# A column inverse DFT in two 64x128 row tiles in place of four 64x64 tiles

## The edit

Each of the products with 64 output partitions (`half` 0 and 1) is joined with its neighbour into one with 128 output partitions. The moving operand, the table of weights and the PSUM bank stay as they are; 8 products for each n become 4.

```diff
--- before.py
+++ after.py
@@ -544,15 +544,14 @@
                 wait(pe, x1_done, 2 * n)
                 pe.sem_inc(idft_begun, 1)
                 for e in range(2):
-                    for half in range(2):
-                        for g in range(G):
-                            rows = slice(64 * g, 64 * g + 64)
-                            at = P * (2 * part + e) + 64 * half
-                            bank = ps[g][64 * half:64 * half + 64, :].rearrange("p (b h e c) -> p b h e c", b=BG, h=CH, e=2)
-                            ins = nc.tensor.matmul(bank[:, :, :, e, :], idft_w[rows, at:at + 64],
-                                                   Vc[v % 2][rows, :, row:row + CH, :], start=True, stop=True)
-                            if e == 1 and half == 1:
-                                ins.then_inc(y_done, 1)
+                    for g in range(G):
+                        rows = slice(64 * g, 64 * g + 64)
+                        at = P * (2 * part + e)
+                        bank = ps[g][:, :].rearrange("p (b h e c) -> p b h e c", b=BG, h=CH, e=2)
+                        ins = nc.tensor.matmul(bank[:, :, :, e, :], idft_w[rows, at:at + P],
+                                               Vc[v % 2][rows, :, row:row + CH, :], start=True, stop=True)
+                        if e == 1:
+                            ins.then_inc(y_done, 1)
 
 
             def transpose_x1(n):
```

## The computation

```python
def layer0(x, W):
    xf = jnp.fft.rfft2(_gn(x), axes=(1, 2))
    out_low = jnp.einsum('bxyc,xycd->bxyd', xf[:, :32, :32, :], W)
    out_f = pad(out_low)                                   # zeros elsewhere
    return x + jnp.fft.irfft2(out_f, s=(512, 512), axes=(1, 2))

def layer1(x, w, b):
    def step(carry, row):
        r = relu(conv_row(row + carry) + b)                # 5 taps, 32 -> 32 channels
        return r, r
    # scan over the 512 rows of _gn(x)
    return x + scan(step, zeros, rows)
```

## Where the time went without the edit

| what | value |
|---|---|
| median of 3 runs | 3435.81 us (3432.73 to 3441.59) |
| profiled execution | 3434.97 us |
| span of its profile | 3433.1 us |
| PE busy | 3216.9 us (94%) |
| PEld (weight loads) busy | 1662.8 us (48%) |
| DVE busy | 2486.1 us (72%) |
| ACT busy | 2009.8 us (59%) |
| mean granted clock of TensorE | 0.972 |

### One profiled run, no edit

How to read it: one execution, slowest core, us unless ns; L and a number is a source line. 1 busy time by engine, 2 the same in 40 slices (tenths; PEclk the granted TensorE clock), 3 DMA queues, 4 the chain that set the end, 5 groups by cost and what they waited for, 6 DMA issues and landing times.

```text
span 3433.1 us, 104625 instructions
## 1 busy us (share of the span) xinstructions
PE 3216.9 (94%) x43798; PEld 1662.8 (48%) x43798; DVE 2486.1 (72%) x4701; ACT 2009.8 (59%) x3988; POOL 55.1 (2%) x100
## 2 busy tenths in 40 slices
PE   6999999954699999999999999999999999999998
PEld 2333333333455555555555555555555555555554
DVE  4666566613488877877777878878888788888887
ACT  5666666613466665666665666656666566666665
POOL 1000000000000000000000000000000000000000
PEclk9999999966899999999999999999999999999999
DMA  9999999838788888887888888888888988888886
GB/s 403 420 409 404 408 408 404 347 60 209 217 227 229 233 229 253 240 229 220 219 258 232 231 228 232 241 248 229 236 230 234 269 234 233 234 234 227 238 239 179
DMA packets 1201373, 897.41 MB, mean 261 GB/s; under 512 B 73744, under 2 KB 1157136, under 8 KB 1168016
## 3 DMA queue, kind: packets, MB, share of 16 engines
q1 hardware_dynamic: 1195152, 885.40, 84.2%
q0 software_dynamic: 3504, 4.81, 0.5%
q10 hardware_dynamic: 2256, 0.52, 0.1%
HBM read 584.43 MB, written 306.18 MB: 259 GB/s over the span
## 4 chain that ended last, share of the span: by engine, by line
PE 85%; DMA 10%; issue 2%; DVE 1%; SPq 1%; ACT 0%; ACTq 0%; DVEq 0%
PE ps L593 38%; PE ps L552 15%; PE ps L619 9%; PE ps L420 9%; DMA arena<-in_x_dram 8%; PE ps L572 7%; PE ps L443 2%; PE ps L507 2%; DMA row_spectra<-arena 1%; PE ps L431 1%; PE ps L493 1%; SPq L293 1%; DMA arena<-modes_out 0%; DMA modes_out<-arena 0%; DVE arena L780 0%
## 5 line engine op out<-in xcount | busy, mean ns | idle before, releaser
L593 PE MATMUL ps<-arena,conv_w 64*64 64x512 f32 x12288 | 1440.3, 591 | 15.8 <-issue 15.7
L695 ACT ACTIVATE arena<-ps,bias 128x512 f32<-128x512 f32 x1024 | 703.4, 689 | 940.3 <-PE ps L593 883.9
L915 DVE SCALAR_TENSOR_TENSOR arena<-ps,neg_bias,arena 128x512 f32<-128x512 f32 x1022 | 767.3, 751 | 472.1 <-PE ps L593 417.5
L593 PEld LDWEIGHTS ps<-arena,conv_w 64*64 64x64 f32 x12288 | 501.0, 133 | 618.6 <-issue 558.7
L927 DVE TENSOR_TENSOR arena<-ps,arena 128x512 f32<-128x512 f32 x1024 | 655.1, 681 | 15.9 <-PE ps L619 15.8
L552 PE MATMUL ps<-arena,tables 64*64 64x256 f32 x8192 | 564.0, 390 | 18.2 <-DVE arena L905 14.1
L655 ACT ACTIVATE arena<-arena 128x512 f32<-128x512 f32 x640 | 408.4, 644 | 249.2 <-DMA arena<-in_x_dram 249.2
L619 PEld LDWEIGHTS ps<-tables,arena 64*128 64x128 f32 x8192 | 336.5, 138 | 425.0 <-issue 425.0
L420 PE MATMUL ps<-arena,tables 128*64 128x512 f32 x2048 | 484.4, 612 | 56.4 <-DMA arena<-in_x_dram 56.3
L712 ACT ACTIVATE arena<-ps,norm 128x256 f32<-128x256 f32 x1024 | 493.5, 569 | 1.0 <-PE ps L572 0.9
L619 PE MATMUL ps<-tables,arena 64*128 64x64 f32 x8192 | 450.0, 229 | 7.9 <-issue 6.0
(11 more groups left out here) (68 smaller groups left out, 848.8 us busy)
## 6 DMA issues: line engine op xcount, KB each, us to landing
arena<-in_x_dram SPq DMA_DIRECT2D x256, 1024.0 KB, 16.1
arena<-in_x_dram SPq DMA_DIRECT2D x512, 512.0 KB, 6.6
out_dram<-arena SPq DMA_DIRECT2D x256, 512.0 KB, 6.3
out_dram<-arena SPq DMA_DIRECT2D x512, 256.0 KB, 3.9
row_spectra<-arena SPq DMA_DIRECT2D x16, 2048.0 KB, 14.7
arena<-row_spectra SPq DMA_DIRECT2D x64, 512.0 KB, 3.9
arena<-modes_out SPq DMA_DIRECT2D x40, 128.0 KB, 11.7
arena<-in_L_conv_W_dram SPq DMA_DIRECT2D x128, 32.0 KB, 2.0
```

Of the source, the lines that this page charges most:

```text
L593: last = nc.tensor.matmul(ps[4 + g][to:to + 64, :], conv[rows, m, :], moving(g, m)[rows], start=(m == 0), stop=(m == 2))
L695: nc.scalar.activation(r[g][t % 2], ps[4 + g][:, :], ACT.Relu, bias=bias[:, 0:1]).then_inc(r_done, 1)
L915: nc.vector.scalar_tensor_tensor(u[g][:, :, :, 1:P + 1], ps[4 + g][:, :].rearrange("p (a q j) -> p a q j", a=2, q=2), neg_bias[:, 0:1], gx ...
```

## A guess before measuring

TensorE was taken to bound the scan. Inverse DFT at 0.88 us and convolution at 2.73 us left the row within 0.02 us, 10 us either way, with a gain up to 31 us possible: 3431 us, range 3400 to 3458.

## Measured

Change in run time: -0.44%.

The changed kernel took 3422.67 us (median of 5 runs, 3418.09 to 3425.62) against 3435.81 us (3432.73 to 3441.75): ratio 0.9956, 95% interval 0.9941 to 0.9972. It is faster by 13 us, within the range that was given, though what was forecast was a gain of 5 us, with no change as likely as a gain. The two profiled executions differ by less, 3434.97 against 3425.62 us (the slowest of the five), and what follows accounts for most of those 9 us.

What follows compares the result with a forecast made beforehand.

Steps and rivals of the forecast that it cites:

- TensorE sets the pace of the scan: In the scan TensorE is the limit, 4.74 us a row; DVE and ACT have slack, so only its own time counts.
- Its chain runs from product to product with no wait behind another engine: TensorE's chain in the scan: a row is the sum of its five groups, 4.74 us, without waits behind other engines.
- Joining the products removes no streaming: Column inverse DFT: 16 records in four tiles and 8 in two both stream 0.86 us; 1.02 us was measured before.
- The switch of tile shape moves from the front of the inverse DFT to its back: The 64x64 to 64x128 switch, 0.16 to 0.18 us, moves ahead of the convolution and is not removed; convolution 2.73 us.
- The inverse DFT falls to 0.88 us, so the row stays within 0.02 us: Scan row: inverse DFT about 0.88 us, convolution 2.73, row within some 0.02 us of before, 10 us either way.
- Halving the weight loads and products is worth nothing, as they are hidden: Column inverse DFT: halving instructions removes no streaming, and the weight loads' 265 us are hidden behind products.
- The slower side: the inverse DFT keeps its 0.16 us and the convolution pays 0.14 more, 3508 us: Scan row: inverse DFT keeps 0.16 us from filling long products behind short; convolution's switch adds 72 us; chance of slower 0.24.

Runs made afterwards that it cites:

- light form: The kernel before with the scan's x loads but for the first image, and the result's stores but for one image, left out: 3367.92 us, ratio 0.9809.

## Review

### Why the prediction was right in its range and what it missed

The main cause of the measured gain is that TensorE no longer stands still for late blocks of its own instructions. These come by DMA, 16,384 bytes or 256 instructions at a time. In the kernel before, each of the ten places in the scan where the array stood over 1 us for no semaphore lies at the first instruction of a block, 1.2 to 1.6 us after its landing. Counting a block as late when its first instruction runs within 1.6 us of its landing, 46 of 298 were late, and TensorE's idle time marked issue was 23.5 us; in the changed kernel none of 269 was, and it was 2.5 us. What long rows took beyond the usual summed to 58.6 us before, 39 us of it in rows with a late block, and 23.4 us after, nearly all around waits for x. With most of the scan's loads and stores left out, so that the DMA engines were busy 0.19 of the time and not 0.84, these waits all but vanished in both kernels (0.9 us and none) and the change was a loss: 3367.92 us before, 3392.14 us after.

Point by point:

- **TensorE sets the pace of the scan.** Right. With the traffic gone TensorE was busy 2444 of 2445 us.
- **"Its chain runs from product to product with no wait behind another engine."** This step failed. It was read from one quiet stretch of a few rows and taken for all 512. There are four waits behind VectorE (9.3 us), and what the sum left out altogether are waits behind no engine. The page had named them: the convolution's products stood 15.7 us behind "issue" before the change. The waits over the whole scan would have shown 23.5 us at five lines.
- **Joining the products removes no streaming.** The group's time fits it: 8 records of 256 columns in two tiles stream for 4 x 256 x 0.84 ns = 0.86 us, as 16 in four tiles do (0.84 ns a column is what products of the first stage took, 8 of 512 columns in 3.43 us with one tile at work), and the group took 0.92 us after 1.02.
- **The switch of tile shape moves from the front of the inverse DFT to its back.** Right: the convolution rose by 0.16 us (2.58 to 2.74; 2.73 was said), with nothing else in it changed. The page "TensorEngine Tiling (Array Packing)" of the Trainium skill, section "Tiling Modes", has the rule that a change of the tiling mode drains TensorE; the trace agrees with it: the weight loads of the convolution began 0.21 us ahead of its first product before and not ahead of it after. The change ahead of the convolution costs 0.16 us, and the one behind it about 0.14 (0.39 us for eight transposes that take 0.25 later in the row).
- **The inverse DFT falls to 0.88 us, so the row stays within 0.02 us.** The term was mis-sized: it measured 0.92 us, and the row grew by 0.058 us, 28 us over 479 usual rows. Given as twice the number of products in the same tiles, the group took 0.95 us, so about half of the 0.06 us that remain above the streaming is paid once a group.
- **Halving the weight loads and products is worth nothing, as they are hidden.** In the array, right. But each is also an instruction to be fetched: 90,806 fell to 82,614, and 354 blocks to 322. That price was not in the sum.
- **The slower side: the inverse DFT keeps its 0.16 us and the convolution pays 0.14 more, 3508 us.** The convolution's part came, with 0.16 us. The inverse DFT's did not: it fell by 0.10 us.

So the forecast time was near by luck. The usual rows, put at 10 us either way, cost +28 us, and a term that was not in the sum, the long rows, gave -35 us. In the profiled pair the two nearly cancel.

Which side of the change keeps the blocks in time is only partly settled. It isn't the slower row: with 4 of 32 channels left out of half of the inverse DFT the changed kernel ran at 4.75 us a row and had 4 late blocks of 271, in 3402.71 us. It isn't the number of instructions alone: with as many as before, new tiles and 4.76 us a row, 15 of 300 were late, against 46 of 298 with the old tiles at 4.74 us. Between 4 and 15 lies what the number may do: a block of 256 instructions lasts 9.0 us in place of 8.1. Between 15 and 46 lies what the tiles or the order of the stream may do: the packets start 3.0 us after the block ahead was begun in place of 3.6. Each is one profiled execution, and they come from more than one chip. And with half of one group of transposes left out, kernels with rows of 4.57 us had 138 late blocks of 231 in the old tiles and with rows of 4.63 us 93 of 221 in the new, though the DMA engines were busy only 0.73 and 0.78 of the time. A fetch starts later where there is data to move, but what sets by how much stays open.

### What to carry to other kernels

When TensorE is the limit and the DMA engines are busy most of the time (0.84 here), look at idle time marked issue over the whole stage, and count TensorE's instructions beside its columns. A standstill in the middle of a group with no semaphore may be a block of instructions that came late; the packets of the instruction queue show whether it is. To price a change in such a kernel, take apart the usual row and the long rows, since they can move in opposite directions. A switch of tile shape only moves when a group is given the shape of one neighbour and the other keeps its own, as here.

### What the runs showed of the hardware

- The instruction fetch of TensorE starts later beside data: in the kernel before, its packet of 16,384 bytes took 1.0 us in both cases, but its start came 3.6 us after the block ahead began to be executed with the full traffic, and 1.4 us with the light one (medians). Where the array stood waiting for a block, its first instruction ran 1.2 to 1.6 us after the landing.
- Less work can cost 390 us: with 8 of 16 transposes of x1 left out of each row the kernel before rose from 3452.61 to 3842.90 us, by 319 us of idle time marked issue in the scan and a mean granted clock of 0.95 there in place of 1.00. An estimate of what the clock took is 0.05 x 2925 us, some 150 us.
- The kernel before took 3425.90 to 3449.82 us over 13 runs on one chip, while its light form stayed within 3365.16 to 3369.08 us in four. On the other chips its medians were 3430.01 to 3452.61 us. That late blocks differ from execution to execution would fit this, but it was not shown.
- A semaphore increment on TensorE's queue is not free amid products: 16 of them made the convolution of a row 0.6 us longer, about 0.037 us each.
